# Two residual blocks over 16 images: the second image's group average in PSUM bank 2, an image of the first pair turned by TensorE, and the results of the last two slots in banks 0 and 1

## The chip, the cores and the metric

The kernel runs on one core of a Trainium2 chip. The time is in device microseconds of one execution; the median of several runs is given.

## The reference

The input x is 16 images of 256 channels by 32 x 32 pixels (1024 tokens), float32. Two blocks follow, each on a group norm with 32 groups and no affine part:

```
h  = conv1_w . gn(x) + b1                 # 256 x 256 per token
m  = mu                                   # 256 x 32, l2-normed columns
3 rounds:  z = softmax_k(h^T m)           # 1024 x 32 per image
           m = l2norm(h . z / (1e-6 + sum_n z))
x1 = x + bn0(conv2_w . relu(m z^T))
theta, phi, g = three 128 x 256 convs of gn(x1)
y  = (theta^T phi / 1024) . g             # no softmax, so associative
out = x1 + bn1(w_w . y + w_b)
```

As the second block has no softmax, phi and g are first multiplied to a 128 x 128 map, and that map, theta's weights, w_w and the residual are folded into one 256 x 256 matrix per image ("the map a"), which is applied to the normed x1.

## The kernel before

**Tiling.** Channels lie on the 128 partitions (two tiles), tokens along the free dimension. Images go in pairs; pair e has its expectation rounds ("em") for both images at once. Operands of products are split into two half-precision parts, hi and lo, and each product is made of three: hi x hi, hi x lo, lo x hi. For the first product of a round the image is also needed with tokens on partitions; the copies xth and xtl are made from xh and xl by DMA transposes on SyncE's queue (`turn_x`, L326).

**Slots.** The program of each engine is written out by hand as slots t = -1 to 9. Slot t runs, interleaved: the group norm of pair g = t+1 (gn), the three rounds of pair t (em), the rebuilding, conv2 and second norm of images a = 2t-2 and b = 2t-1 (cv), and the maps and results of images p = 2t-3 and a-2 (lp), q = 2t-5 (lq). Slot -1 has only gn, slot 7 no gn, slot 8 neither gn nor em, slot 9 only lp and lq. The order within a slot is that of the source on each engine, and each engine takes its list strictly in order; between engines there are semaphores. `act_out(l, "out2")` is the count that ScalarE reaches when it has copied the third of four results of image l out of PSUM (`finish`, L493), `vec_gn2(c, "grp")` the one when VectorE has read the group average of image c (gm, L857).

**PSUM.** There are eight banks. Bank 0 holds logits and softmax, bank 1 the small products of the rounds, 2 and 3 conv2, 4 and 5 the rebuilt image and phi/g, 7 small things. Bank 6 holds three things in turn: the result (`result`, four per image, 128 x 512), the group average of x1 (`average_x1`, L1395) and the map a (`apply_theta`). In slots 8 and 9 some results go to bank 2.

**The end of a slot** on TensorE is `g_phi(a)`, `apply_ww(a)`, `average_x1(b)`, `apply_theta(a)`, and then the next slot begins with `gather` (L1278, L1287, L1295). VectorE has in this order mat_h and mat_l (the 128 x 128 map), the last statistics of b, uu_h and uu_l (L1021, L1023: the parts of the map times w_w), gm and four more small operations of the group norm (L857 to L864), then `map_sum(a)` (L1030, tmp_w), then the next slot's `mean_mass` (L913). GpSimd takes the root of the variance (L407), ScalarE norms image b with it (L543).

**The first pair** (slot -1): ScalarE norms and halves columns 0 to 639 of the four tiles, VectorE the other 384 (L749 to L756), GpSimd makes the lo part x_l of the first 640 (L434). Then come the logits (first hi parts, from L1263 on also lo), the softmax (L889, L891, the exponential L458 on ScalarE, L896, L900, the hi part z L467), and the gather.

Of the kernel before, what the change touches and what calls it, by code (L numbers as in the profile page):

```python
# [31 lines left out]
P = 128  # L32
CT = 2
# [14 lines left out]
FIRST = 640  # L48
TINY = 2.0 ** -60
# [50 lines left out]
def build(nc, x_dram, pack_dram, out_dram):  # L100
    B = x_dram.shape[0]
    with ExitStack() as ctx:
# [110 lines left out]
        g2_ps = ps[:, 6, 0:CT * 2 * SUBS]  # L213
# [25 lines left out]
        def next_names(r):  # L239
# [36 lines left out]
        act_w = steps("act_w", ["rsqrt", "csqrt"])  # L276
        pe_w = steps("pe_w", ["mp0"])
        vec_w = steps("vec_w", [
            "rv0", "rv1", "cv0", "cv1",
            "w1h", "w1l", "muh", "mul", "b1h", "b1l", "b1reph", "b1repl", "mphi", "mplo", "bmhi", "bmlo",  # L280
            "sum0", "sum1", "sum2", "sum3",
            "xs0", "xs1", "xs2", "xs3", "xh0", "xh1", "xh2", "xh3", "xl0", "xl1", "xl2", "xl3",
            "ident16", "w1th", "w1tl", "b1s",
# [27 lines left out]
        def _(sp):  # L311
# [38 lines left out]
            def slot(t, em, cv, lp, lq, gn, more):  # L350
# [7 lines left out]
                if gn:  # L358
                    turn_x(t + 1, 0)
                    turn_x(t + 1, 1)  # L360
# [30 lines left out]
        def _(pool):  # L391
# [24 lines left out]
            def slot(t, em, cv, lp, lq, gn):  # L416
# [3 lines left out]
                if gn:  # L420
# [6 lines left out]
                    for k in range(PC):  # L427
# [5 lines left out]
                        n = N if em else FIRST  # L433
# [11 lines left out]
        def _(act):  # L445
# [106 lines left out]

            def slot(t, em, cv, lp, lq, gn):
# [9 lines left out]
                if lq:  # L563
                    finish(q, 1, t - 3, 3, 6 if em else 2)
                if lp and not cv:
                    x1_hi(p, 1, 0)
                    norm_x1(p, 1, 1)
                    x1_hi(p, 1, 1)
                    finish(a - 2, 0, t - 2, 0)
                    finish(a - 2, 0, t - 2, 1, 2)  # L570
# [5 lines left out]
                if lp and cv:  # L576
                    finish(a - 2, 0, t - 2, 0)
# [37 lines left out]
                if lp and cv:  # L615
                    finish(a - 2, 0, t - 2, 1)
                    finish(a - 2, 0, t - 2, 2)
                if first:

                    for k in range(PC):  # L620
                        norm_x(g, k, FIRST)
                        x_hi(g, k, FIRST)
                if gn and not first:
                    norm_x(g, 0)
                if lp:
                    pg_hi(p, 3)
                if lp and not cv:
                    finish(a - 2, 0, t - 2, 2)
                    finish(a - 2, 0, t - 2, 3, 2)
# [8 lines left out]
                if lp and cv:  # L638
                    finish(a - 2, 0, t - 2, 3)
# [27 lines left out]
                if lp:  # L667
                    finish(p, 1, t - 2, 0)
# [16 lines left out]
                if lp and not gn:  # L685
                    finish(p, 1, t - 2, 1, 6 if cv else 2)
                if lp:
                    finish(p, 1, t - 2, 2)
                if lp and not cv:
                    finish(p, 1, t - 2, 3, 2)  # L690
# [7 lines left out]
        def _(dve):  # L698
# [6 lines left out]
            def first_weights():  # L705
# [14 lines left out]
                for i in range(2):  # L720
                    nc.vector.tensor_copy(b1rep[i][:, :, :], b1pair[i][:, :].unsqueeze(2).to_broadcast([P, CT, P])
                                          ).then_inc(vec_w.sem, 1)

# [8 lines left out]
            def second_weights():  # L732
                nc.vector.tensor_copy(ident16[:, :], ident).then_inc(vec_w.sem, 1)
# [11 lines left out]
            def first_x():  # L745
# [109 lines left out]
            def group_x1(c):  # L855
                dve.wait_ge(*pe_gn2(c, "avg"))
                nc.vector.tensor_reduce(gm2[:, :, :].rearrange("p c s -> p (c s)"),  # L857
                                        g2_ps.rearrange("p (c s) -> p c s", s=SUBS), AX_X,
# [363 lines left out]
        def _(pe):  # L1222
# [44 lines left out]

            def gather(e, r):

                soft, hi = (vec_em, act_em) if r else (vec_s0, act_s0)  # L1270
                for i in range(PAIR):
                    if r == 0:
                        pe.wait_ge(xtl_turned[i], (e + 1) * 16 * CT)
# [6 lines left out]
                if r == 0:  # L1280
                    for i in range(PAIR):
                        pe.wait_ge(xth_turned[i], (e + 1) * 16 * CT)
# [57 lines left out]
            def transpose_z(e, i, cv):  # L1340

                pe.wait_ge(*vec_em(e, "zdup"))
                if not exists(e - 1):
                    pe.wait_ge(*vec_w(0, "ident16"))
# [45 lines left out]
            def average_x1(c, free):  # L1390
# [4 lines left out]
                nc.tensor.matmul(g2_ps, group, mv2[:, :, :, :].rearrange("p c s j -> p (c s j)"),  # L1395
# [98 lines left out]
            def slot(t, em, cv, lp, lq, gn):  # L1494
# [7 lines left out]
                if lq and not em:  # L1502

                    result(q, 1, 3, vec_x1(p, "x1_2"), 2)
                if lp and not cv:
                    result(a - 2, 0, 0, None)
                    result(a - 2, 0, 1, act_out(q, "out3"), 2)
# [7 lines left out]
                if lp and cv:  # L1515
                    result(a - 2, 0, 0, act_out(q, "out3") if lq and em else None)
# [19 lines left out]
                if lp and cv:  # L1536
                    result(a - 2, 0, 1, act_out(a - 2, "out0"))
# [17 lines left out]
                if lp and cv:  # L1555
                    result(a - 2, 0, 2, act_out(a - 2, "out1"))
# [8 lines left out]
                if lp and cv and not em:  # L1565
                    result(a - 2, 0, 3, act_out(a - 2, "out2"))
# [114 lines left out]
```

## Time and profile before

| | us |
|---|---|
| median of 3 runs | 646.36 (645.28 to 646.94) |
| the profiled execution | 646.62 |
| its span, first to last instruction | 644.8 |
| TensorE (PE) busy | 528.8, 82% |
| VectorE (DVE) busy | 488.7, 76% |
| ScalarE (ACT) busy | 377.0, 58% |
| GpSimd (POOL) busy | 158.8, 25% |

The profile is one execution. Busy times of different engines overlap, so they don't add up to the span. PEld is TensorE's loading of weights, which runs beside its products. In a timeline each row is an instruction, or equal ones in a row, with its start and its duration, and in brackets the engine's idle time ahead of it and whose end released it; TensorE's products are pipelined, so one row's start plus its duration overlaps the next row. The chain is followed back from the last instruction, at each step to what released it. DVE names such as "tmp_w" are the kernel's tensors.

### The profile page before, as it was taken

What the parts mean: (1) busy time and instruction counts of PE and PEld (TensorE: products, weight loads), DVE (VectorE), ACT (ScalarE), POOL (GpSimd) and SP (SyncE); (2) the same over time, 40 slices, a digit from 0 to 9 for tenths busy, and PEclk for the clock granted to TensorE, in tenths of its full rate; (3) what the DMA queues carried; (4) which work ended last, traced back from release to release, by engine and by line L of the source; (5) the groups of instructions that cost most, each with busy time, mean ns of one, the idle gap of its engine ahead of it and who ended that gap; (6) DMA issues with size and microseconds to landing.
All of it is one profiled execution on the core that took longest, in us unless ns stands there. A gap on an engine that the chain in (4) does not pass through costs nothing.

```text
span 644.8 us, 19365 instructions
## 1 busy us (share of the span) xinstructions
PE 528.8 (82%) x8202; PEld 378.0 (59%) x8202; DVE 488.7 (76%) x1313; ACT 377.0 (58%) x596; POOL 158.8 (25%) x99
## 2 busy tenths in 40 slices
PE   0254547686999989998989899989999899889876
PEld 0144544455666757666667667666766667545543
DVE  5657758867778887888887897888788878776732
ACT  4424624673678648863887377847786523655452
POOL 0600410062304411350217020612053200330230
PEclk9999978779899999999999999999999999999999
DMA  6660092239005920495038601880077004111012
GB/s 271 105 223 2 8 227 97 67 66 262 4 1 161 252 82 3 165 170 193 3 126 166 235 2 48 209 271 3 2 212 183 2 3 165 66 66 67 22 78 99
DMA packets 81270, 70.63 MB, mean 110 GB/s; under 512 B 68640, under 2 KB 68640, under 8 KB 81056
## 3 DMA queue, kind: packets, MB, share of 16 engines
q1 hardware_dynamic: 81184, 69.39, 38.4%
q8 instruction: 65, 1.06, 0.7%
q14 instruction: 21, 0.17, 0.1%
HBM read 35.83 MB, written 16.78 MB: 82 GB/s over the span
## 4 chain that ended last, share of the span: by engine, by line
PE 50%; DVE 34%; ACT 6%; issue 4%; POOL 2%; DMA 1%; SPq 1%; POOLq 0%; ACTq 0%
PE ps L1228 21%; PE ps L1234 11%; PE ps L1295 6%; DVE st L821 4%; PE ps L1278 3%; DVE pg_l L1013 3%; DVE ps L891 3%; DVE ps L900 3%; DVE esum L896 3%; DVE lmax L889 2%; PE ps L1287 2%; ACT ps L458 2%; PE ps L1320 2%; PE ps L1371 2%; DVE rec_l L994 1%
## 5 line engine op out<-in xcount | busy, mean ns | idle before, releaser
L434 POOL TENSOR_TENSOR x_l<-xs,x_h 128x1024 f16<-128x1024 f32 (+1 forms) x32 | 69.1, 2172 | 75.7 <-ACT x_h L530 75.7
L413 POOL TENSOR_TENSOR x_l<-x,x_h 128x1024 f16<-128x1024 f32 x32 | 69.4, 2175 | 73.1 <-ACT x_h L551 72.2
L1013 DVE SCALAR_TENSOR_TENSOR pg_l<-ps,pg_h 128x512 f16<-128x512 f32 x64 | 43.4, 678 | 24.4 <-ACT pg_h L483 24.4
L1228 PE MATMUL ps<-wpg_l,x_h 128*128 128x256 f16 x256 | 59.4, 273 | 0.0
L1228 PE MATMUL ps<-wpg_h,x_h 128*128 128x256 f16 x256 | 59.4, 273 | 0.0
L483 ACT ACTIVATE pg_h<-ps 128x512 f16<-128x512 f32 x64 | 37.4, 595 | 35.3 <-PE ps L1234 35.3
L407 POOL TENSOR_TENSOR gscale<-gv,minus_half 128x2 f32<-128x2 f32 x16 | 11.1, 696 | 161.8 <-DVE mshift L864 161.8
L1228 PE MATMUL ps<-x_h,a_h 128*128 128x512 f16 x128 | 48.7, 381 | 2.0 <-DVE a_h L1036 2.0
L1228 PE MATMUL ps<-mp_h,x_h 128*128 128x32 f16 x768 | 42.1, 179 | 10.1 <-ACT x_h L530 8.7
L1228 PE MATMUL ps<-rec_h,w2t_h 128*128 128x512 f16 x128 | 49.6, 388 | 0.0
L1228 PE MATMUL ps<-rec_h,w2t_l 128*128 128x512 f16 x128 | 49.5, 387 | 0.0
L1228 PEld LDWEIGHTS ps<-mp_h,x_h 128*128 128x128 f16 x768 | 40.5, 97 | 14.8 <-ACT x_h L530 8.8
L1228 PE MATMUL ps<-x_l,a_h 128*128 128x512 f16 x128 | 48.5, 379 | 0.0
L452 ACT ACTIVATE rec_h<-ps 128x512 f16<-128x512 f32 x64 | 35.6, 592 | 18.1 <-PE ps L1371 17.9
L426 POOL TENSOR_TENSOR gscale<-gv,minus_half 128x4 f32<-128x4 f32 x8 | 8.1, 1008 | 153.3 <-DVE gv L846 153.3
L1005 DVE SCALAR_TENSOR_TENSOR x<-ps,xres 128x512 f32<-128x512 f32 x64 | 43.2, 685 | 2.9 <-PE ps L1234 2.5
L994 DVE SCALAR_TENSOR_TENSOR rec_l<-ps,rec_h 128x512 f16<-128x512 f32 x64 | 42.1, 681 | 1.2 <-ACT rec_h L452 1.2
L522 ACT ACTIVATE xs<-image,gshift,gscale 128x1024 f32<-128x1024 f32 (+1 forms) x32 | 37.2, 1190 | 9.9 <-DVE gshift L869 9.9
L1295 PE MATMUL ps<-zz,xt_h 128*128 128x32 f16 x1536 | 42.9, 179 | 0.0
L1278 PE MATMUL ps<-zz,xt_l 128*128 128x32 f16 x768 | 23.7, 180 | 22.1 <-ACT zz L467 21.1
L821 DVE BATCH_NORM_STATS2 st<-x 128x6 f32<-128x512 f32 x64 | 41.6, 681 | 0.0
L1295 PEld LDWEIGHTS ps<-zz,xt_h 128*128 128x128 f16 x1536 | 41.2, 98 | 0.0
(225 smaller groups left out, 1486.4 us busy)
## 6 DMA issues: line engine op xcount, KB each, us to landing
image<-x_dram SPq DMA_DIRECT2D x16, 1024.0 KB, 7.2
xres<-x_dram SPq DMA_DIRECT2D x16, 1024.0 KB, 7.6
out_dram<-pack SPq DMA_DIRECT2D x16, 512.0 KB, 6.6
out_dram<-ob SPq DMA_DIRECT2D x16, 512.0 KB, 7.4
pack<-pack_dram SPq DMA_DIRECT2D x1, 1280.0 KB, 11.7
pack<-pack_dram SPq DMA_DIRECT2D x1, 939.0 KB, 4.7
xt_h<-x_h SPq DMA_TRANSPOSE x32, 4.0
xt_l<-x_l SPq DMA_TRANSPOSE x32, 3.4
```

The costliest lines, as they stand in the source:

```text
L413: nc.gpsimd.tensor_tensor(x1l[:, i, ct, :], x1[:, i, ct, :], x1h[:, i, ct, :], ALU.subtract).then_inc(pool_gn2.sem, 1)
L434: nc.gpsimd.tensor_tensor(xl[:, k, 0:n], xs[:, k, 0:n], xh[:, k, 0:n], ALU.subtract).then_inc(pool_gn1.sem, 1)
L483: nc.scalar.activation(ph[:, 2 * j:2 * j + 2, :].rearrange("p t c -> p (t c)"), ps[:, 4 + j % 2, :], ACT.Copy, scale=S_PHI / (S_XN * S_W)) ...
L522: nc.scalar.activation(xs[:, k, 0:n], x[:, k, 0:n], ACT.Identity, bias=gshift1[:, k:k + 1], scale=gscale1[:, k:k + 1]).then_inc(act_gn1.se ...
L821: nc.vector.bn_stats(st2[:, ct, h, :], x1[:, i, ct, h * HALF:(h + 1) * HALF]).then_inc(vec_gn2.sem, 1)
L994: nc.vector.scalar_tensor_tensor(rl[:, ct, h * HALF:(h + 1) * HALF], ps[:, 4 + j % 2, :], 0.0, rh[:, ct, h * HALF:(h + 1) * HALF], ALU.max ...
L1005: nc.vector.scalar_tensor_tensor(x1[:, i, ot, h * HALF:(h + 1) * HALF], ps[:, 2 + j % 2, :], 1.0 / (S_M * S_Z * S_W2), xres[:, CT * i + ot ...
L1013: nc.vector.scalar_tensor_tensor(pl[:, 2 * j:2 * j + 2, :].rearrange("p t c -> p (t c)"), ps[:, 4 + j % 2, :], S_PHI / (S_XN * S_W), ph[:, ...
L1228: nc.tensor.matmul(out, p, q, start=start and i == j == 0, stop=False, skip_group_check=True)
L1234: last = nc.tensor.matmul(out, p, q, start=False, stop=i == len(terms) - 1, skip_group_check=True)
L1278: nc.tensor.matmul(v_ps[:, ct, i, :], xtl[:, CT * i + ct, tile, :], zz[:, i, tile, 0, :], start=i == tile == ct == 0, stop=False, skip_gro ...
L1295: last = nc.tensor.matmul(v_ps[:, ct, i, :], xth[:, CT * i + ct, tile, :], zz[:, i, tile, q, :], start=False, stop=tile == NT - 1 and q == ...
```

## The change

1. `average_x1` writes bank 6 for image a and bank 2 for image b. The average of b no longer waits for a result to be copied out, and `apply_theta(a)` waits for the copying of out2 instead of the reading of b's average; conv2 of the next slot (bank 2) waits for that reading.
2. For pair 0, image 1 is turned by TensorE: four times eight 128 x 128 transposes into banks 2 to 5, each bank copied to xth or xtl by ScalarE, ahead of the first exponential in its list; the four DMA transposes of that image go. For this, `ident16` is made earlier. In slot -1, GpSimd's x_l now covers columns 0 to 511 and VectorE's 512 to 1023, with a wait for ScalarE's x_h, piece by piece.
3. In slots 8 and 9 the results alternate between banks 1 and 0; each waits for the copying of the result before the last one. `average_x1(a)` in slot 8 waits for out2 of image q.

```
+LO_FIRST = 512
...
-        g2_ps = ps[:, 6, 0:CT * 2 * SUBS]
+        g2_ps = [ps[:, bank, 0:CT * 2 * SUBS] for bank in (6, 2)]
...
                 if gn:
                     turn_x(t + 1, 0)
-                    turn_x(t + 1, 1)
+                    if em:
+                        turn_x(t + 1, 1)
...
-                        n = N if em else FIRST
+                        n = N if em else LO_FIRST
                         nc.gpsimd.tensor_tensor(xl[:, k, 0:n], xs[:, k, 0:n], xh[:, k, 0:n],
...
+            def copy_turned(name, dst, bank):
+
+                act.wait_ge(*pe_w(0, name))
+                nc.scalar.activation(dst.rearrange("p t k -> p (t k)"), ps[:, bank, :].bitcast(F16),
+                                     ACT.Copy).then_inc(act_w.sem, 1)
...
                 if lq:
-                    finish(q, 1, t - 3, 3, 6 if em else 2)
+                    finish(q, 1, t - 3, 3, 6 if em else 0)
...
                 if lp and cv:
-                    finish(a - 2, 0, t - 2, 0)
+                    finish(a - 2, 0, t - 2, 0, 6 if em else 1)
...
                         norm_x(g, k, FIRST)
                         x_hi(g, k, FIRST)
+                    for k in range(CT, PC):
+                        copy_turned(f"turnh{k}", xth[:, k, :, :], k)
+                    for k in range(CT, PC):
+                        copy_turned(f"turnl{k}", xtl[:, k, :, :], 2 + k)
...
                 for k in range(PC):
                     dve.wait_ge(*vec_w(0, f"xh{k}"))
-                    nc.vector.tensor_tensor(xl[:, k, FIRST:N], xs[:, k, FIRST:N], xh[:, k, FIRST:N],
+                    dve.wait_ge(*act_xh(0, f"xh{k}"))
+                    nc.vector.tensor_tensor(xl[:, k, LO_FIRST:N], xs[:, k, LO_FIRST:N], xh[:, k, LO_FIRST:N],
                                             ALU.subtract).then_inc(vec_w.sem, 1)
...
+            def turned(e, i, by_dma, by_act):
+
+                if e == 0 and i == 1:
+                    pe.wait_ge(*act_w(0, by_act))
+                else:
+                    pe.wait_ge(by_dma[i], (e + 1 - i) * 16 * CT)
+
+            def turn_first(src, k, part, bank):
+
+                if part == "h":
+                    pe.wait_ge(*act_xh(0, f"xh{k}"))
+                else:
+                    pe.wait_ge(*pool_gn1(0, f"xl{k}"))
+                pe.wait_ge(*vec_w(0, f"x{part}{k}"))
+                for tile in range(NT):
+                    last = nc.tensor.transpose(ps[:, bank, :].bitcast(F16)[:, tile * P:(tile + 1) * P],
+                                               src[:, k, tile * P:(tile + 1) * P], ident16[:, :])
+                last.then_inc(pe_w.sem, 1)
...
                 if cv:
-                    if not em:
-                        pe.wait_ge(*act_out(q, "out3"))
-                    conv2(a, 0, vec_x1(a - 1, "x1_2") if exists(a - 1) else None)
+                    conv2(a, 0, vec_gn2(a - 1, "grp") if exists(a - 1) else None)
...
                 if lp:
-                    apply_theta(p, vec_gn2(a, "grp") if cv else act_out(p - 1, "out3"))
+                    apply_theta(p, vec_gn2(a, "grp") if cv else vec_l1(p - 1, "af1"))
...
+                if gn and not em:
+                    for k in range(CT, PC):
+                        turn_first(xh, k, "h", k)
                 if gn:
                     round_logits(g, 0)
+                if gn and not em:
+                    for k in range(CT, PC):
+                        turn_first(xl, k, "l", 2 + k)
...
                 if lp and not cv:
 
-                    result(p, 1, 1, act_out(p - 1, "out3"), 2)
-                    result(p, 1, 2, act_out(p, "out0"))
-                    result(p, 1, 3, act_out(p, "out1"), 2)
+                    result(p, 1, 1, act_out(p - 1, "out3"), 0)
+                    result(p, 1, 2, act_out(p, "out0"), 1)
+                    result(p, 1, 3, act_out(p, "out1"), 0)
                 if cv:
                     apply_ww(a)
-                    average_x1(b, act_out(p, "out2") if lp else vec_gn2(a, "grp"))
+                    average_x1(b, None)
                 if cv:
-                    apply_theta(a, vec_gn2(b, "grp"))
+                    apply_theta(a, (act_out(p, "out2") if em else vec_l1(p, "af1")) if lp else vec_gn2(a, "grp"))
```

## Rows read from the trace of the kernel before

**Rows 1.** The page: TensorE's busy time; the chain that ended last, by engine.
```profile
PE 528.8 (82%) x8202; PEld 378.0 (59%) x8202; DVE 488.7 (76%) x1313; ACT 377.0 (58%) x596; POOL 158.8 (25%) x99
...
PE 50%; DVE 34%; ACT 6%; issue 4%; POOL 2%; DMA 1%; SPq 1%; POOLq 0%; ACTq 0%
```

**Rows 2.** The list of waits: us in total, times, longest.
```profile
PEld ps L1228 <- DVE gm L857: 5.4, 8, 0.8
```

**Rows 3.** Timeline of VectorE, end of slot 4: start, us, [idle before <- releaser].
```profile
365.21 0.42 DVE L1021 TENSOR_SCALAR uu_h<-ps 128x256 f16<-128x256 f32 x1
365.67 0.42 DVE L1023 SCALAR_TENSOR_TENSOR uu_l<-ps,uu_h 128x256 f16<-128x256 f32 x1
...
367.10 0.87 DVE L1030 SCALAR_TENSOR_TENSOR tmp_w<-ident,diag,ps 128x256 f32<-128x256 f32 x2 [0.27 <-PE ps L1234]
...
368.52 0.23 DVE L913 TENSOR_SCALAR mass<-ps 128x64 f32<-128x64 f32 x1 [0.55 <-PE ps L1287]
```

**Rows 4.** Timeline of TensorE, the same boundary.
```profile
366.23 0.28 PE L1228 MATMUL ps<-uu_h,wth_h 128*128 128x256 f16 x1 [0.69 <-DVE gm L857]
...
366.68 0.38 PE L1234 MATMUL ps<-uu_l,wth_h 128*128 128x256 f16 x2
...
367.05 0.95 PE L1278 MATMUL ps<-zz,xt_l 128*128 128x32 f16 x32
```

**Rows 5.** Timeline of ScalarE, the same boundary: two results copied out.
```profile
362.14 0.69 ACT L493 ACTIVATE ob<-ps,bias 128x512 f32<-128x512 f32 x1 [0.70 <-PE ps L1234]
...
371.41 0.69 ACT L493 ACTIVATE ob<-ps,bias 128x512 f32<-128x512 f32 x1 [2.22 <-PE ps L1234]
```

**Rows 6.** The chain, end of slot 1: start, us, what.
```profile
161.16 1.04 PE ps L1228 x4
```

**Rows 7.** ScalarE, TensorE, GpSimd, ends of slots 7 and 8 (timelines).
```profile
570.99 0.67 ACT L493 ACTIVATE ob<-ps,bias 128x512 f32<-128x512 f32 x1
...
572.92 0.39 PE L1371 MATMUL ps<-zt,mt 128*128 128x512 f16 x1 [0.79 <-DVE rec_l L994]
...
614.95 0.69 POOL L407 TENSOR_TENSOR gscale<-gv,minus_half 128x2 f32<-128x2 f32 x1 [13.43 <-DVE mshift L864]
...
621.17 0.38 PE L1421 MATMUL ps<-brow,sixteens 128*128 128x512 f16 x1 [1.78 <-ACT x_h L551]
```

**Rows 8.** The first pair: groups by line, timelines; turns and copies from later slots.
```profile
L434 POOL TENSOR_TENSOR x_l<-xs,x_h x4: 1392/1620/4562, 19.2 to 26.9; 128x640 f16<-128x640 f32 x4
...
L756 DVE TENSOR_TENSOR x_l<-xs,x_h x4: 552/552/553, 20.1 to 21.5; 128x384 f16<-128x384 f32 x4
...
28.31 0.61 PE L1263 MATMUL ps<-brow_m,quarters 128*128 128x512 f16 x1 [2.52 <-POOL x_l L434]
28.71 1.06 PE L1234 MATMUL ps<-mp_h,x_l 128*128 128x32 f16 x32
...
31.27 0.58 ACT L458 ACTIVATE ps<-ps 128x512 f32<-128x512 f32 x1 [7.42 <-DVE ps L891]
...
34.37 0.59 PE L1278 MATMUL ps<-zz,xt_l 128*128 128x32 f16 x16 [4.60 <-ACT zz L467]
...
35.91 0.61 PE L1278 MATMUL ps<-zz,xt_l 128*128 128x32 f16 x16 [0.96 <-DMA xt_l<-x_l]
...
L657 ACT ACTIVATE zt<-ps x16: 1018/1023/1024, 79.5 to 548.5; 128x1024 f16<-128x1024 f16 x16
...
343.75 0.45 PE ps L1349 x8
```

**Rows 9.** Timelines of GpSimd and VectorE in slot 8.
```profile
597.12 4.40 POOL L413 TENSOR_TENSOR x_l<-x,x_h 128x1024 f16<-128x1024 f32 x2 [2.81 <-ACT x_h L551]
...
597.69 0.87 DVE L1030 SCALAR_TENSOR_TENSOR tmp_w<-ident,diag,ps 128x256 f32<-128x256 f32 x2
```

**Rows 10.** The core's span and mean clock; the page's granted clock, 40 slices, tenths.
```profile
core 0: 644.8 us, clock 0.976
...
PEclk9999978779899999999999999999999999999999
```

More of the change, by code:

```diff
@@ L722, in first_weights @@
                                           ).then_inc(vec_w.sem, 1)
+                nc.vector.tensor_copy(ident16[:, :], ident).then_inc(vec_w.sem, 1)
                 dve.wait_ge(*pe_w(0, "mp0"))
@@ L1342, in transpose_z @@
                 pe.wait_ge(*vec_em(e, "zdup"))
-                if not exists(e - 1):
-                    pe.wait_ge(*vec_w(0, "ident16"))
                 if cv:
@@ L1502, in slot @@
                 if lq and not em:
-                    result(q, 1, 3, vec_x1(p, "x1_2"), 2)
+                    result(q, 1, 3, act_out(q, "out1"), 0)
                 if lp and not cv:
-                    result(a - 2, 0, 0, None)
-                    result(a - 2, 0, 1, act_out(q, "out3"), 2)
+                    result(a - 2, 0, 0, act_out(q, "out2"), 1)
+                    result(a - 2, 0, 1, act_out(q, "out3"), 0)
                 if cv:
@@ L1515, in slot @@
                 if lp and cv:
-                    result(a - 2, 0, 0, act_out(q, "out3") if lq and em else None)
+                    if em:
+                        result(a - 2, 0, 0, act_out(q, "out3") if lq else None)
+                    else:
+                        result(a - 2, 0, 0, act_out(q, "out2"), 1)
                 if em:
@@ L1536, in slot @@
                 if lp and cv:
-                    result(a - 2, 0, 1, act_out(a - 2, "out0"))
+                    result(a - 2, 0, 1, *((act_out(a - 2, "out0"), 6) if em else (act_out(q, "out3"), 0)))
                 if lp:
@@ L1555, in slot @@
                 if lp and cv:
-                    result(a - 2, 0, 2, act_out(a - 2, "out1"))
+                    result(a - 2, 0, 2, *((act_out(a - 2, "out1"), 6) if em else (act_out(a - 2, "out0"), 1)))
                 if em:
@@ L1565, in slot @@
                 if lp and cv and not em:
-                    result(a - 2, 0, 3, act_out(a - 2, "out2"))
+                    result(a - 2, 0, 3, act_out(a - 2, "out1"), 0)
                 if cv:
@@ L1571, in slot @@
                 if lp and not cv:
-                    result(a - 2, 0, 2, act_out(a - 2, "out0"))
+                    result(a - 2, 0, 2, act_out(a - 2, "out0"), 1)
                 if lp:
@@ L1576, in slot @@
                 if lp and not cv:
-                    result(a - 2, 0, 3, act_out(a - 2, "out1"), 2)
+                    result(a - 2, 0, 3, act_out(a - 2, "out1"), 0)
                 if cv:
-                    average_x1(a, act_out(a - 2, "out3") if lp else None)
+                    average_x1(a, act_out(a - 2 if em else q, "out3" if em else "out2") if lp else None)
                     rebuild(b, 1, 2, None)
@@ L1600, in slot @@
                     conv2(b, 3, None)
+                if gn and not em:
+                    for k in range(CT, PC):
+                        turn_first(xh, k, "h", k)
                 if gn:
                     round_logits(g, 0)
+                if gn and not em:
+                    for k in range(CT, PC):
+                        turn_first(xl, k, "l", 2 + k)
                 if lp:
-                    result(p, 1, 0, None)
+                    result(p, 1, 0, *((None, 6) if em else (act_out(a - 2, "out2"), 1)))
                 if cv:
@@ L1619, in slot @@
                 if lp and not gn and cv:
-                    result(p, 1, 1, act_out(p, "out0"))
+                    result(p, 1, 1, *((act_out(p, "out0"), 6) if em else (act_out(a - 2, "out3"), 0)))
                 if cv:
```

41 lines of the change are left out of this document (20 added, 21 removed).

## The prediction

> **What bounds the kernel now.** I read the page first, then the list of who waited for whom, then the chain of waits, and the timelines only where the chain crosses code that the change touches. The page shows TensorE busy 82% of the span, and a chain that ended last of which half is TensorE and a third VectorE [rows 1]. So no engine is the bound by itself: the work is handed back and forth between the two, and an idle time counts only where the chain runs through it. The list of waits has one entry that the change aims at: TensorE idle eight times, 5.4 us in all, until VectorE has reduced the group average of image b (gm, L857), each time ahead of apply_theta [rows 2]. The timeline of one such place shows that the chain does run through it. VectorE makes uu_h, uu_l, then gm; only then does TensorE start apply_theta (366.23), and the next slot's gather (L1278) begins at 367.05 right behind it [rows 3, 4]. The gather is what VectorE's next mean_mass waits for (0.55 us idle, 368.52) [rows 3]. Five boundaries look alike to 0.02 us (slots 2 to 6, 68.1 us apart); slot 1 is the same at a lower clock; slots 7 and 8 end differently.
>
> **Part 1, the average in bank 2 (every slot with conv).** Now the average of image b and apply_theta(a) share bank 6, so apply_theta must wait until gm has been read. After, apply_theta needs only uu_h, uu_l and out2 of the previous image. uu_h ends at 365.21 + 0.42 = 365.63; TensorE starts some 0.06 us after its operand (gm's end to 366.23 shows that), so at 365.69. Its four first products take 366.68 - 366.23 = 0.45 us, to 366.14, and uu_l is there at 365.67 + 0.42 + 0.06 = 366.15. The second half therefore starts at 366.15 in place of 366.68: 0.53 us earlier, and the gather with it [rows 3, 4]. What becomes late next? VectorE still does the whole group arithmetic, to 366.83 (map_sum's 367.10 less the 0.27 that it then idled), and goes on with map_sum, 0.87 us, at once; it is free by 367.73 (pieces overlap a little), and mean_mass will be wanted at 368.52 - 0.53 = 367.99, so 0.26 us of cover are left [rows 3]. ScalarE's first result of the new slot has 2.22 us of idle time ahead of it, so its unmoved norm of image b does not bind [rows 5]. The added wait on out2 stood one instruction earlier before (at the average); behind it on TensorE now queue apply_theta and the gather, but out2's activation is over at 362.83, 2.9 us ahead [rows 5]. The average itself gains nothing: VectorE takes gm only behind uu_l. conv2's new wait (the average of the slot before read out) is met many us earlier: nothing.
>
> Slot 1 runs apply_theta at the low clock: the same four products take 1.04 us there [rows 6], so uu_l is no longer what the second half waits for, and the whole move of the start counts: 366.23 - 365.69 = 0.54 us, taken over from the boundary above.
>
> Slots 7 and 8 have the same TensorE wait, but the chain leaves through ScalarE. At the end of slot 7, TensorE's next stall is for rec_l at 572.92, which comes from a ScalarE activation at 570.99 that stands behind the norm of image b. At the end of slot 8, the root on GpSimd at 614.95 and the hi part on ScalarE lead to TensorE's start at 621.17 after 1.78 us idle [rows 7]. Both start from gm, and gm stays behind uu_l on VectorE. I count zero for both; if TensorE's earlier start did count there, it would be another 2 x 0.53 us.
>
> Sum of part 1: 5 x 0.53 + 0.54 = 3.2 us.
>
> **Part 2, the first pair.** TensorE turns image 1 of pair 0 (32 transposes), ScalarE copies four banks out, and four of eight transposing DMAs go. Before, the first gather stops 0.96 us for the last of them: its first half starts at 34.37, its second at 35.91, and the second half takes 0.61, so it is done at 36.52 [rows 8]. The eight transposes of a bank follow each other within 0.45 us, a copy of 128x1024 takes 1.02 us [rows 8]. The h turns stand ahead of the first logits, but the second half of these waits until 28.31 for GpSimd's x_l anyway, and TensorE is idle 2.52 us there, so they are hidden, and so are their copies. The l turns stand behind the logits and their copies stand **ahead of the exponential** in ScalarE's queue. That is the price: with the logits' end at T (28.71 + 1.06 = 29.77 before), the exponential started at T + 1.50 (31.27). After, the turns are done at T + 0.5 and T + 0.95, the two copies run from T + 0.55 to about T + 2.5. The exponential comes 0.95 us later. From it to the gather are 34.37 - 31.27 = 3.10 us, and the gather's two halves, now unbroken, take about 1.05: done at T + 6.6, thus with an unchanged T at 36.4, as good as before.
>
> What remains is whether T moves. x_l is split at 512 in place of 640: GpSimd's share shrinks by a fifth, VectorE's pieces grow from 0.55 to an estimated 0.69 us. GpSimd's four pieces took 1.39 us at best, but 4.56 at worst, while VectorE worked beside it without a break [rows 8]. Shrunk to 1.39 x 512 / 640 = 1.11, and with VectorE's piece k now waiting for ScalarE's x_h of that piece, which opens gaps, GpSimd starts earlier; but VectorE's pieces and its weights then fall between GpSimd's. Bounds for the last piece's end: at the best 4 x 1.11 behind the moment when VectorE first pauses (about 20.8: its first piece starts at 20.1) and one VectorE piece of 0.69 for each of three interruptions, near 27.3; at the worst as now, or 0.5 later if one weight conversion gets in between. I take 0.4 earlier: nearer to the present value, as the sum of both engines' work barely changes. So part 2 gives 0.5 us, bounds -0.4 and 1.2.
>
> The Trainium skill has a rule that speaks against this part: its page SBUF — State Buffer (Who interferes with whom) says that VectorE with two SBUF inputs and GpSimd share one port pair as an exclusive lock, so that the second to issue blocks fully. The 4.56 us against 1.39 agree [rows 8]. By that rule moved columns only change who holds the pair, part 2 would give 0.1 and the sum 3.3 us instead of 3.7.
>
> **Part 3, alternating banks in the last two slots.** It frees results from waiting for the copy two before. TensorE's stalls in these slots are for rec_l, x_h, x_l and the map a_h (the first two in [rows 7]); none is for a result's bank. I cost it at nothing. ident16, made earlier on VectorE, lies under TensorE's first products: nothing.
>
> **Sum.** 3.2 + 0.5 = 3.7 us. The profiled execution took 646.62 us (span 644.8), so 642.9 by it; it lies 0.26 above the median of 646.36, from which I predict **642.6 us**.
>
> **The rivals.**
> (a) VectorE becomes what is late at the boundary. Map_sum now runs while GpSimd takes the root of image b; if it were held up for that 0.69 us [rows 7] from 366.85 on, it would end at 368.4, mean_mass would come only 0.07 us earlier, and five boundaries would give 0.4 instead of 2.65: 645.0 from the median, within noise of no change. Against it: map_sum took 0.87 us also in the midst of a GpSimd subtraction [rows 9]. Chance 0.10.
> (b) The tail gains too: slots 7 and 8 add 1.06 us, 641.5. Against it speak the ScalarE stretches above. Chance 0.10.
> (c) Slower: the clock. The mean of 0.976 over 644.8 us [rows 10] means 2 x 0.024 x 644.8 = 31 us at 1.2 GHz, all of it in slices 6 to 11 of 40, ahead of 180 us, where TensorE has long idle stretches. The start and slot 1 shift by half a us, and which stretches fall to 1.2 GHz may shift with them. At that level the same products take about twice as long (1.04 against 0.45) [rows 4, 6], so a TensorE-bound stretch costs half its length: it takes 7.4 more us at 1.2 GHz to cancel the gain, 11.3 to make the kernel measurably slower; with 13 it would be 649. For it: such stretches exist right there. Against it: idle times in front of the falls don't grow. Chance 0.05.
> (d) The change does not do what it says: apply_theta still starts behind gm, because TensorE's own queue or out2 holds it. Then part 2 alone is left: 645.9. Against it, out2 is early and uu_h stands ahead of gm on VectorE [rows 3, 5]. Chance 0.05.
>
> **How the numbers follow.** Forecast 0.70, (a) 0.10, (b) 0.10, (c) 0.05, (d) 0.05. The measurement can tell about 0.3% from no change, 1.9 us. The forecast and (b) are faster by more than that, (a) and (d) are not, (c) is slower: faster 0.80, same 0.14, slower 0.06. The forecast's own range is 641.6 to 643.8 from part 2's bounds and a little noise; it is stretched over (b) below and most of the way to (a) above: 641.0 to 644.8.
>
> **What would show it.** The wait of TensorE for gm vanishes from the list; boundaries from 2 to 6 lie 67.5 instead of 68.1 us apart; the L1030 group no longer waits for TensorE; the first exponential comes later after the logits, but the gather runs unbroken. The forecast is wrong if the boundaries keep 68.1 us, or if VectorE's mean_mass no longer waits for TensorE and is late itself, or if the clock's mean falls.

## The result, and the profile after

The changed kernel takes **643.39 us** (median; 641.67 to 645.25), the kernel before in the same comparison 646.36 (644.13 to 648.82). The ratio is 0.9956, with an interval of 0.9947 to 0.9966: 3.0 us or 0.44% faster. Forecast were 642.6 and a range of 641.0 to 644.8. Direction and size hold; the two terms of the sum don't, as what follows shows: part 1 was to give 3.2 us and part 2 0.5, and it is part 2 that carries the gain.

The profiled execution took 642.76 us, with a span of 640.9 and a mean granted clock of 0.939 (before: [rows 10]). These lines of its page answer to [rows 1] and to the clock row of [rows 10]:

```profile
PE 533.0 (83%) x8234; PEld 382.4 (60%) x8234; DVE 490.0 (76%) x1313; ACT 380.9 (59%) x600; POOL 157.0 (25%) x99
...
PEclk9965659888999999998999899999999899999999
...
PE 51%; DVE 35%; ACT 8%; issue 4%; POOL 1%; DMA 1%; POOLq 0%; ACTq 0%
```

The chain still passes between TensorE and VectorE. New are the three single eights in the clock row behind slice 10: the clock falls where it did not in [rows 10].

**The end of a slot.** This is the end of slot 5 in VectorE's timeline of the changed kernel, the counterpart of [rows 3], at a place where the clock did not fall:

```profile
429.73 0.42 DVE L1034 TENSOR_SCALAR uu_h<-ps 128x256 f16<-128x256 f32 x1
430.19 0.42 DVE L1036 SCALAR_TENSOR_TENSOR uu_l<-ps,uu_h 128x256 f16<-128x256 f32 x1
430.53 0.17 DVE L870 TENSOR_REDUCE gm<-ps 128x4 f32<-128x16 f32 x1
...
431.27 0.87 DVE L1043 SCALAR_TENSOR_TENSOR tmp_w<-ident,diag,ps 128x256 f32<-128x256 f32 x2
432.57 0.23 DVE L926 TENSOR_SCALAR mass<-ps 128x64 f32<-128x64 f32 x1 [0.43 <-PE ps L1319]
```

And TensorE's timeline there, for [rows 4]:

```profile
429.19 0.28 PE L1241 MATMUL ps<-wwt_h,mat_h 128*128 128x256 f16 x1 [1.24 <-DVE mat_l L1036]
...
430.30 0.27 PE L1241 MATMUL ps<-uu_h,wth_h 128*128 128x256 f16 x1 [0.24 <-DVE uu_h L1034]
430.73 0.38 PE L1247 MATMUL ps<-uu_l,wth_h 128*128 128x256 f16 x2
431.10 0.95 PE L1310 MATMUL ps<-zz,xt_l 128*128 128x32 f16 x32
...
431.90 0.63 PE L1319 MATMUL ps<-zz,ones 128*128 128x64 f16 x16
```

`apply_theta` starts at 430.30, ahead of gm (430.53). The idle entry of [rows 2] is gone from the list of waits. Map_sum (tmp_w) no longer waits for TensorE, and the mass sum still does (it idles 0.43 us for L1319), so VectorE is not late. The start of the mass sum minus the start of uu_h is 432.57 - 429.73 = 2.84 us here and 368.52 - 365.21 = 3.31 in [rows 3]: 0.47 less.

**But the clock falls at other slot ends.** This happens at the ends of slots 3, 4 and 6. The same kernel in windows of 2 us around the end of slot 3 (busy us of each engine with instruction counts, granted clock, DMA share, GB/s), and its wait for mat_l and its gather there in TensorE's timeline:

```profile
290.00:292.00 2.00, 0.85 (x16) 0.68 (x13) 1.97 (x6) 0.24 (x1) 0.00 (x0) 1.00 1.00 342
292.00:294.00 2.00, 1.67 (x11) 1.17 (x12) 1.70 (x9) 0.00 (x0) 0.00 (x0) 0.89 0.44 178
294.00:296.00 2.00, 2.00 (x56) 1.94 (x55) 1.10 (x4) 1.00 (x3) 0.70 (x1) 0.50 0.00 0
296.00:298.00 2.00, 2.00 (x70) 1.88 (x68) 1.11 (x4) 0.61 (x1) 0.00 (x0) 0.76 0.04 8
```

```profile
292.09 0.28 PE L1241 MATMUL ps<-wwt_h,mat_h 128*128 128x256 f16 x1 [1.23 <-DVE mat_l L1036]
...
294.34 1.01 PE L1310 MATMUL ps<-zz,xt_l 128*128 128x32 f16 x32
295.19 1.01 PE L1319 MATMUL ps<-zz,ones 128*128 128x64 f16 x16
```

TensorE idles for mat_l, the granted clock goes from 1.00 to 0.50 (2.4 to 1.2 GHz), and the sixteen products of L1319 take 1.01 us in place of 0.63. What this adds up to is seen best in the start of VectorE's first mass sum of each slot (from the timelines: in slot 0, and then for slots 1 to 7 the distance from the slot before):

| kernel | first | 1 | 2 | 3 | 4 | 5 | 6 | 7 |
|---|---|---|---|---|---|---|---|---|
| before | 37.42 | 57.55 | 69.55 | 67.85 | 68.07 | 68.08 | 68.08 | 68.10 |
| after | 35.32 | 57.14 | 68.11 | 67.28 | 68.39 | 68.66 | 67.67 | 68.35 |
| part 1 alone | 37.54 | 57.14 | 68.09 | 67.29 | 68.45 | 68.75 | 67.64 | 68.50 |
| part 2 alone | 35.04 | 57.18 | 68.47 | 67.85 | 68.08 | 68.09 | 68.10 | 68.08 |
| after, filled | 35.53 | 57.87 | 68.12 | 67.28 | 67.62 | 67.63 | 67.64 | 67.63 |
| after, filled, gm wait back | 35.70 | 57.86 | 69.31 | 67.84 | 68.10 | 68.08 | 68.09 | 68.09 |

Behind slot 2 the changed kernel has three periods above 68.3, each with a fall, and two undisturbed ones of 67.28 and 67.67.

**The first pair.** The groups of the lo parts, by line, in the changed kernel (ns: least, median, most; start of the first and last), for [rows 8]:

```profile
L436 POOL TENSOR_TENSOR x_l<-xs,x_h x4: 1601/1602/2575, 19.2 to 24.9; 128x512 f16<-128x512 f32 x4
...
L769 DVE TENSOR_TENSOR x_l<-xs,x_h x4: 683/1493/1516, 20.1 to 24.0; 128x512 f16<-128x512 f32 x4
```

Then TensorE's timeline, and below it ScalarE's:

```profile
22.36 1.03 PE L1296 MATMUL ps<-ident,x_h 128*128 128x128 f16 x8 [7.11 <-DVE x_l L769]
23.95 1.03 PE L1296 MATMUL ps<-ident,x_h 128*128 128x128 f16 x8 [0.55 <-ACT x_h L532]
...
26.95 1.02 PE L1247 MATMUL ps<-mp_h,x_l 128*128 128x32 f16 x32
27.82 1.05 PE L1296 MATMUL ps<-ident,x_l 128*128 128x128 f16 x16
...
33.41 1.01 PE L1310 MATMUL ps<-zz,xt_l 128*128 128x32 f16 x32 [4.54 <-ACT zz L469]
```

```profile
28.46 1.94 ACT L558 ACTIVATE xt_l<-ps 128x1024 f16<-128x1024 f16 x2 [2.42 <-PE ps L1296]
30.29 0.60 ACT L460 ACTIVATE ps<-ps 128x512 f32<-128x512 f32 x1
```

GpSimd's worst piece is 2.58 us where it was 4.56, its last ends near 26.5 instead of 28.3, the logits end at 26.95 + 1.02 = 27.97 instead of 29.77. The gather runs unbroken, and the first mass sum comes 2.1 us earlier.

**Slots 7 and 8.** TensorE's timeline at the two places of [rows 7]:

```profile
569.19 0.39 PE L1401 MATMUL ps<-zt,mt 128*128 128x512 f16 x1 [1.26 <-DVE rec_l L1007]
...
617.19 0.38 PE L1451 MATMUL ps<-brow,sixteens 128*128 128x512 f16 x1 [1.79 <-ACT x_h L553]
```

The earlier start of slot 7 is spent in waiting for rec_l (1.26 in place of 0.79), and the wait at the end of slot 8 is the same. What apply_theta gains there is lost before that product: from one to the other are 7.29 us (609.90 to 617.19), and were 6.84 (614.33 to 621.17).

### The profile page after: what moved, and what is told of

Same layout as the page of the kernel before. It is cut to its first block, busy times and chain, and to the rows that moved or that the text cites. A ratio compares the mean times of both kernels' runs of the same rounds, so it can differ in the third digit from the quotient of the medians.

```text
span 640.9 us, 19426 instructions
## 1 busy us (share of the span) xinstructions
PE 533.0 (83%) x8234; PEld 382.4 (60%) x8234; DVE 490.0 (76%) x1313; ACT 380.9 (59%) x600; POOL 157.0 (25%) x99
## 3 DMA queue, kind: packets, MB, share of 16 engines
q8 instruction: 65, 1.06, 0.7%
## 4 chain that ended last, share of the span: by engine, by line
PE 51%; DVE 35%; ACT 8%; issue 4%; POOL 1%; DMA 1%; POOLq 0%; ACTq 0%
PE ps L1241 22%; PE ps L1247 11%; PE ps L1327 6%; DVE st L834 4%; PE ps L1310 3%; DVE pg_l L1026 3%; DVE ps L913 3%; DVE esum L909 3%; DVE ps L904 3%; DVE lmax L902 2%; PE ps L1319 2%; ACT ps L460 2%; PE ps L1401 2%; PE ps L1352 1%; DVE rec_l L1007 1%
## 5 line engine op out<-in xcount | busy, mean ns | idle before, releaser
L436 POOL TENSOR_TENSOR x_l<-xs,x_h 128x1024 f16<-128x1024 f32 (+1 forms) x32 | 67.2, 2115 | 75.7 <-ACT x_h L532 75.7
```

The lines of the kernel that those rows point to most:

```text
L436: nc.gpsimd.tensor_tensor(xl[:, k, 0:n], xs[:, k, 0:n], xh[:, k, 0:n], ALU.subtract).then_inc(pool_gn1.sem, 1)
```

## The experiments

Two theories stood against each other. **A**: each part does what the prediction said. **B**: part 1's gain is taken back by the clock, and part 2 makes the time.

**One part at a time.** Part 1 alone is, on the kernel before, the change of `g2_ps`, of the waits of conv2 and of one result in bank 2 in the last slots, and of the two waits below:

```
-                    average_x1(b, act_out(p, "out2") if lp else vec_gn2(a, "grp"))
+                    average_x1(b, None)
...
-                    apply_theta(a, vec_gn2(b, "grp"))
+                    apply_theta(a, act_out(p, "out2") if lp else vec_gn2(a, "grp"))
```

> The kernel before with part 1 alone (average of image b in bank 2, apply_theta(a) freed from it); slots 8 and 9 keep their banks 6 and 2. Theory A (the wait is on the chain): TensorE's wait for gm is gone, boundaries without a fall of the clock are 0.46 us shorter, as in the changed kernel's trace; six of them are 2.8 us, less some 0.8 for each boundary where the clock falls to 1.2 GHz: 643.6 to 645.5. Theory B (the gain of the change is all in the first pair, and what a boundary gains the clock takes back): 646.0 to 646.4. The start up to 95 us is that of the kernel before in both.

Measured: 646.28 us, ratio 0.9991 (0.9976 to 1.0005). TensorE's wait for gm is gone, and the time with it is not.

Part 2 alone is the turning, its copies and the split at 512, and part 3 alone the banks of the last two slots (as in the diff above):

> The kernel before with part 2 alone (image 1 of pair 0 turned by TensorE, x_l split at 512, ident16 earlier). My prediction's term: 0.5 us, 645.9. Theory A from the changed kernel's trace: logits end 1.8 us earlier, the first mass sum 2.1, the end of slot 0 2.8 us earlier: 643.6; boundaries unchanged at 68.1 us and TensorE's wait for gm still eight times. Theory B (the clock, which falls from 30 us on in the changed kernel's record, takes it back): no faster than 645.9.

> The kernel before with part 3 alone (results of slots 8 and 9 in banks 1 and 0; the average of b still in bank 6). Prediction: nothing, 646.4 within 0.3 us, since no stall of TensorE in these slots is for a result's bank. Rival: TensorE's two stalls for a copied result ahead of the average go and the end comes about 1 us earlier, 645.4.

Measured: part 2 alone 643.88 us, ratio 0.9949 (0.993 to 0.9968); part 3 alone 646.2, ratio 0.9997 (0.9981 to 1.0014). So part 2 by itself gives what the whole change gives, and part 3 nothing, as forecast. The granted clock in the page of part 1 alone:

```profile
PEclk9986669879999999998999899999999899999999
```

The same row of part 2 alone:

```profile
PEclk9965658788999999999999999999999999999999
```

And of part 3 alone:

```profile
PEclk9997669888899989998999899999999999999999
```

Part 1 alone shows the same three falls behind slice 10 as the changed kernel; its undisturbed periods are 67.29 and 67.64. Part 2 alone keeps the periods of 68.1 us and has no fall there. Part 3 alone has the old slot end and nevertheless falls at four of them, the ends of slots 2 to 5: the sixteen products of L1287 take 1.01, 1.01, 1.01 and 0.96 us there and not 0.63 (the fourth fall is too short to show in the row). So the fall is not peculiar to part 1. Of two executions with the old slot end, the kernel before has none behind slot 1, and part 3 alone has four.

**What makes part 2's gain.** The first run has the turning products by themselves, with their results unused and the DMAs kept:

```
+                if gn and not em:
+                    for k in range(CT, PC):
+                        turn_first(xh, k, "h", k)
                 if gn:
                     round_logits(g, 0)
```

(and the same for the l turns behind the logits.)

> The kernel before, plus the 32 transposes of the first pair on TensorE, which nobody copies or reads; the DMA transposes stay, x_l stays split at 640. Theory A (the turns keep TensorE busier, so that its products at 35 to 45 us run at a higher clock): the first u and norm of slot 0 come some 0.7 us earlier relative to the first mass sum (the four 128x64 products of L1320 take 0.5 instead of 1.13 us), and the granted clock's record falls already near 31 us instead of 88. Theory B (the turns are without effect on the clock): the same as before, 646.4, record from 88 us on.

Measured: 646.72 us, ratio 0.9994 (0.9977 to 1.0011). More work for TensorE ahead of the logits does not give the gain by itself: the interval leaves 1.5 us at most, and the first mass sum of the profiled execution comes 0.8 us earlier (36.58). The next run puts the split back and keeps the new order of waits:

```
-LO_FIRST = 512
+LO_FIRST = 640
```

> The changed kernel with x_l split at 640 columns again (GpSimd 640, VectorE 384); the turns and their copies stay. Theory A (the split is what moves the first logits' end from 29.8 to 28.0 us): GpSimd's last x_l ends near 28.3 again, the logits' end at 29.8, and 1.5 to 1.8 us of the gain are gone: 645.0. Theory B (the turns, or the new wait of VectorE, moved it): logits' end stays near 28.0 to 28.5 and the time near 643.4.

Measured: 643.08 us, ratio 0.9956 (0.9941 to 0.997). The logits end at 28.31 us: of the 1.8 us by which T (the logits' end, as in the prediction) moved, the split gives 0.34. The rest is left to what this kernel shares with the changed one and before_turns does not. VectorE's lo parts in its timeline:

```profile
19.98 0.55 DVE L769 TENSOR_TENSOR x_l<-xs,x_h 128x384 f16<-128x384 f32 x1
20.71 4.84 DVE L769 TENSOR_TENSOR x_l<-xs,x_h 128x384 f16<-128x384 f32 x3 [0.18 <-ACT x_h L532]
```

The pieces are as large as in [rows 8], but VectorE now waits for ScalarE's x_h ahead of its second one. GpSimd's first piece takes 2.68 us (19.10 to 21.78) where it took 4.56, and VectorE's last three take 4.84 in place of 1.49. The other things that this kernel shares with the changed one come later: ScalarE's first copy of a turned bank starts at 23.67. So the wait is the likely cause, by elimination; no run has the wait alone. The last run moves the second of the two l copies that stand ahead of the exponential behind it:

```
-                    for k in range(CT, PC):
-                        copy_turned(f"turnl{k}", xtl[:, k, :, :], 2 + k)
+                    copy_turned("turnl2", xtl[:, 2, :, :], 4)
...
+                if first:
+                    copy_turned("turnl3", xtl[:, 3, :, :], 5)
```

> The changed kernel with the last of the four copies of turned tiles behind the first exponential on ScalarE, instead of both l copies ahead of it. By my term (the exponential starts 0.95 us late behind the copies): the first mass sum 0.9 us earlier and the time about 0.9 lower, 642.5. Rival: the clock takes what is gained in slot 0, as TensorE's products lie at 1.2 GHz there anyway, and the time is 643.4 within 0.4.

Measured: 642.28 us, ratio 0.9942 (0.9924 to 0.996), and the first mass sum at 33.93, 1.4 us earlier than in the changed kernel's profile. The gather starts 1.06 us earlier (32.35 and 33.41), 0.21 of it from an earlier T; the rest fits what the prediction put on the copies. The gain in the whole time (1.1 us by the medians) is not clear of the intervals.

**What the falls cost.** The idle time for mat_l is filled with products that nobody reads:

```
+                if cv and lp and gn:
+                    pe.wait_ge(*vec_s0(g, "zlo0"))
+                    for n in range(5):
+                        nc.tensor.matmul(ps[:, 0, :], ones16[:, :], w2t[0][:, :, :].rearrange("p c o -> p (c o)"),
+                                         start=True, stop=True, skip_group_check=True)
                 if cv:
                     apply_ww(a)
```

> The changed kernel, plus five products of 512 columns on TensorE (ones by conv2's weights into bank 0, read by nobody) ahead of apply_ww(a) at the ends of slots 2 to 6, where TensorE idles 1.23 us for mat_l. Theory A (part 1 saves 0.46 us at each boundary, but the clock falls to 1.2 GHz behind this idle time in some of them and takes 0.8 to 1.1 us each): no fall from 180 us on, every boundary period 67.6 to 67.7 us; the three falls of the profiled run are saved, so about 2 us faster than the changed kernel, 641.3, and the runs lie closer together. Theory B (falls come from elsewhere, or the fill costs more than it keeps): same as the changed kernel or slower, 643.4 to 645.

The second kernel has the same products and part 1's gain taken away, by the old wait:

```
+                    pe.wait_ge(*vec_gn2(b, "grp"))
                     apply_theta(a, ...)
```

> As after_fill, but apply_theta(a) waits for gm of image b again, as before the change: part 1 undone where the clock cannot fall. Theory A: 0.46 us more at six boundaries, about 2.5 us slower than after_fill, 643.9; TensorE's wait for gm is back, periods 68.1. Theory B (part 1 is worth nothing, as part1_only's time suggests): the same as after_fill within 0.6 us.

Measured: 639.92 us, ratio 0.9907 (0.9886 to 0.9927), and 644.25, ratio 0.9963 (0.9946 to 0.998). The first one's clock row and its slot end in TensorE's timeline:

```profile
PEclk9956659889999999999999999999999999999999
```

```profile
360.67 0.28 PE L1241 MATMUL ps<-wwt_h,mat_h 128*128 128x256 f16 x1 [0.16 <-DVE mat_l L1036]
...
361.78 0.27 PE L1241 MATMUL ps<-uu_h,wth_h 128*128 128x256 f16 x1 [0.24 <-DVE uu_h L1034]
```

The slot end of the second one, in the same view:

```profile
363.05 0.28 PE L1241 MATMUL ps<-wwt_h,mat_h 128*128 128x256 f16 x1 [0.15 <-DVE mat_l L1036]
...
364.61 0.28 PE L1241 MATMUL ps<-uu_h,wth_h 128*128 128x256 f16 x1 [0.69 <-DVE gm L870]
```

With the idle time for mat_l down from 1.24 to 0.16, no fall is left from slot 2 to slot 7, and all late periods are 67.63 us, against 68.09 with the old wait. Where no fall is left, part 1 is worth 0.46 us at each of these slot ends. In all the two kernels differ by 3.6 us (0.9963 less 0.9907, times 646.7). The profiles put 2.4 of it into the periods 3 to 7 and 1.2 into period 2 (68.12 and 69.31), which also varies with the old wait in place: 69.55 in the kernel before, 68.33 in part 3 alone. Against the changed kernel the products save 3.5 us by the medians, and the three falls of its profile explain 2.5 of them.

The same products on the kernel before, and on part 1 alone:

> The kernel before, with five unused products of 512 columns ahead of apply_ww(a) in the slots where TensorE idles for mat_l. Theory A (the clock falls behind that idle, and part 1 alone brings them about at nearly every boundary of the second half, while the kernel before has them in some executions only): the profile shows no fall behind slot 1, slot periods 68.08 us, and a time near 646.0, that is at most 0.6 below the kernel before, with less spread than it. Theory B (the filling makes any version faster, for another reason than a fall): about 3.5 us less, 643, as it gave the changed kernel.

> Part 1 alone, with the same five unused products. Part 1 alone took 646.28. Theory A (part 1 gains 0.46 us at each of some six boundaries and a bit in slot 1, and gives it back in clock falls): periods of 67.6 us, no fall behind slot 1, and 642.5 to 643.3. Theory B (part 1 gives nothing but what a fall or its absence gives any version): 646, level with the kernel before with the same products.

Measured: 645.4 us, ratio 0.9999 (0.9984 to 1.0013), and 643.22, ratio 0.9964 (0.9951 to 0.9977). From slot 4 to slot 7 the periods are 68.08 to 68.09 and 67.62 to 67.63 us, and no fall is left in them. So the products by themselves make nothing faster: the kernel before gains nothing from them (though its times spread as widely as ever, 644.37 to 648.32, against the expectation). Its profiled execution is the slowest of them and has a fall elsewhere, in slot 7: the granted clock of 552 to 560 us is 0.83 and not 1.00, and that slot's mat_h starts 1.65 us later than in the kernel before (567.56 and 565.91), where slot 7's first mass sums were 0.09 us apart. Part 1 is worth 0.0035 or 2.3 us with them, and 0.0009 or 0.6 without, which can't be told from nothing. Theory B stands for part 1.

**The two cures together, and the early clock.** The later copy and the filling products in one kernel:

> The changed kernel with both cures: the last copy of the turned lo parts behind the first exponential, and the five unused products. The two alone took 642.28 and 639.92 where the changed kernel took 643.39. If they add (one acts in the first 35 us, the other behind 160 us): 638.8, range 638.3 to 639.3, the first mass sum at 33.9 and periods of 67.6 us. If the earlier exponential merely moved the early clock's change: 639.9.

Measured: 640.0 us, ratio 0.9917 (0.9898 to 0.9935). They don't add in the median: it is what the rival forecast (639.9) and not the sum (638.8). Yet in the profiled execution every first mass sum from slot 0 to slot 7 stands 1.5 to 1.6 us ahead of the filled kernel's (33.97 and 497.69 against 35.53 and 499.32). With six runs each, and executions that differ by 3 us, this stays open. The last kernel adds products to slot 0 of this one, where the clock is low longest:

```
+            def early(e, n):
+                if e == 0:
+                    for _ in range(n):
+                        nc.tensor.matmul(ps[:, 2, :], ident16[:, :], w1[0][:, :, :].rearrange("p c o -> p (c o)"),
+                                         start=True, stop=True, skip_group_check=True)
...
+                early(e, 10)      # gather, ahead of its first wait
+                early(e, 2)       # apply_w1 and square_norms
+                early(e, 5)       # next_bases
+                early(e, 12)      # transpose_m
```

> The kernel with both cures, and in slot 0 unused products of 512 columns ahead of each of TensorE's waits: 10 ahead of the gather, 5 ahead of next_bases, 2 each ahead of apply_w1 and square_norms, 12 ahead of the turned bases. They cost nothing where they end within the idle time (10 last 2.1 us at the high level and 4.3 at the low one, the idle time is 4.5 to 5.6). Theory A (slot 0 runs at the low clock because TensorE idles so much there, and that is the largest loss left): the products on the chain of slot 0, some 8.5 us a round over three rounds at the low level, halve: up to 12 us, a time between 628 and 636, slot 1's first mass sum at 80 to 87 in place of 91.8. Theory B (what holds the clock down there is not the idle time): the first mass sum of slot 1 stays at 91.8 or comes up to 2 later, and 640 to 642.

Measured: **636.36 us**, ratio 0.9847 (0.9822 to 0.9871), 1.5% faster than the kernel before and the best of all. The time lies just above theory A's range. Slot 1's first mass sum is at 88.61, later than theory A's 80 to 87 and 3.2 us earlier than without these products (91.81). From 40 to 60 us the windows of the kernel without and then of the one with them read:

```profile
40.00:60.00 20.00, 10.18 (x245) 9.28 (x245) 14.80 (x43) 9.96 (x20) 0.00 (x0) 0.59 0.01 2
```

```profile
40.00:60.00 20.00, 13.31 (x268) 9.02 (x269) 16.02 (x48) 8.95 (x18) 1.01 (x1) 0.91 0.01 2
```

The clock is granted 0.91 in place of 0.59. Why it gives 3 us by slot 1 and not 12 is shown in part by the gather of round 1, in TensorE's timeline with the products of slot 0:

```profile
51.73 0.63 PE L1330 MATMUL ps<-zz,ones 128*128 128x64 f16 x16
52.19 1.76 PE L1338 MATMUL ps<-zz,xt_h 128*128 128x32 f16 x64
```

and in the same view of the filled kernel without them, in round 2:

```profile
74.40 1.01 PE L1319 MATMUL ps<-zz,ones 128*128 128x64 f16 x16
75.22 1.89 PE L1327 MATMUL ps<-zz,xt_h 128*128 128x32 f16 x64
```

The products of 64 columns take 0.63 instead of 1.01, those of 32 columns 1.76 instead of 1.89: the narrow ones hardly feel the clock.

## Why the prediction came out so

**Part 1's mechanism was right, its size nearly so.** TensorE's wait for gm went, apply_theta starts behind uu_h, map_sum waits for nothing, VectorE is not late (rival (a) fell), out2 holds nothing (rival (d) fell). A slot end gains 0.46 and not 0.53 us: the start lies 0.14 us behind uu_h's end in the chain of waits (430.16 to 430.30), where the step "starts some 0.06 us after its operand" had been read from gm.

**The step that failed for part 1 is the sum "5 x 0.53 + 0.54".** It took over five boundaries from an execution in which none of them had a fall, and counted that as the kernel's nature. Part 1 alone measured 0.6 us, which can't be told from nothing, and 2.3 to 3.6 where the falls were filled away. Rival (c) named the mechanism, with a chance of 0.05, but looked for it "ahead of 180 us", and against it set that "idle times in front of the falls don't grow". They don't: the idle time for mat_l is 1.24 us with the change, and was the same in the kernel before, here at the end of slot 4:

```profile
364.68 0.28 PE L1228 MATMUL ps<-wwt_h,mat_h 128*128 128x256 f16 x1 [1.24 <-DVE mat_l L1023]
```

The falls came behind it all the same, at three of five places. In the table a period with a fall is 0.7 to 1.0 us longer than an undisturbed one, more than the 0.46 that the place gains. Why part 1 makes a fall likelier than the old slot end is not settled; shown is only that with the idle time filled, these falls and the loss are gone.

**Part 2 was mis-sized, 0.5 us for 2.7.** The failing term is T. "I take 0.4 earlier" chose near to the present because "the sum of both engines' work barely changes", and the best end of the bounds, near 27.3 for GpSimd's last piece, assumed pieces of 1.11 us. It ended near 26.5, with pieces of 1.6 and 2.58: that bound put a GpSimd piece and a VectorE piece one behind the other (1.11 + 0.69 = 1.80 us), and the two together took 1.56 (GpSimd's last three start at 21.77, 23.33 and 24.89). The sum of work was the wrong measure: before, VectorE's four pieces and the weight conversions behind them ran in one stretch, and GpSimd's first piece lasted 4.56 us beside them. Now VectorE's pieces are the long ones (1.49 us for 512 columns, where 384 took 0.55) and GpSimd's flow between them. Nothing in the chain waits for VectorE's pieces as long as GpSimd is the last, so who is held up decides.

The page SBUF — State Buffer of the Trainium skill (Who interferes with whom) says that the engine which issues first holds the shared ports and the other blocks; the stretched pieces of both engines agree with it. The 0.1 us that the prediction drew from it is contradicted by the 1.8 us of T: who holds the pair was itself worth the time.

The other terms of part 2 held. The exponential starts T + 2.32 (30.29) in place of T + 1.50, 0.82 later where 0.95 was forecast, and taking one copy away brings the first mass sum 1.4 us forward. The gather ends its two halves at 33.41 + 1.01 = 34.42, T + 6.45 for the forecast T + 6.6. The eight turns ahead of the logits took 1.03 us and not 0.45, and their cover was only just long enough: the hi products are issued up to 26.50 and GpSimd's last piece ends at 26.49. Of the 3.8 us by which part 2 alone leads from slot 2 on in its profile, 2.4 stand at the first mass sum, 0.4 come in slot 0 and 1.1 in slot 1. That last one varies without part 2 too: the same period is 69.55 us in the kernel before and 68.33 in part 3 alone. The medians say 2.7.

**Slots 7 and 8 and part 3 at nothing** were right, and for the reasons given: what TensorE gained at its start there, 0.47 and 0.45 us, went into later waits, so rival (b) fell.

**The reading of the clock was wrong.** "31 us at 1.2 GHz" came from a mean in which the kernel before reads 1.00 until 88 us. The chain of waits of that kernel shows otherwise, in the first line from slot 0 and in the second from slot 4:

```profile
36.52 0.85 PE ps L1287 x16
...
318.20 0.47 PE ps L1287 x16
```

while the windows of the stretch that follows the first line show a full clock:

```profile
40.00:60.00 20.00, 9.78 (x245) 8.79 (x244) 14.47 (x42) 9.31 (x19) 0.00 (x0) 1.00 0.16 63
60.00:80.00 20.00, 10.84 (x261) 9.86 (x261) 13.61 (x40) 11.46 (x15) 6.76 (x4) 1.00 0.01 2
```

TensorE is as busy there as the changed kernel in its recorded 0.6. So slot 0 ran at the low clock in both kernels, and the record of one begins at a later fall. The mean went from 0.976 to 0.939 almost wholly by that: from 30 to 88 us it reads 1.00 in the one and 0.62 in the other. The three falls at the slot ends are a loss, but a small part of it (0.96 from 290 to 380 us and 0.94 from 490 to 520). The test that the prediction set, to be wrong "if the clock's mean falls", was therefore void.

In sum the time came out 0.8 us above the forecast because a gain of 3.2 that was mostly lost and a gain of 0.5 that was five times as large nearly made the same total. That the total fits is luck.

## What to carry to other kernels

A wait that is taken away counts only if the engine behind it keeps its clock: look at the granted clock right behind the idle times next to the one you remove, in more than one execution, and try what unused products in the remaining idle time do; here they turned 643.39 into 639.92, and in the kernel with the later copy a second set in slot 0 turned 640.0 into 636.36. When two engines slow each other, don't add up their work: ask which of them the chain waits for, and give that one the gaps. Undo a change part by part even when the total agrees with the forecast.

## What the runs showed of the hardware

- An idle time of TensorE of 1.24 us is followed by a fall from 2.4 to 1.2 GHz in some executions and places and not in others (in the changed kernel at three of five slot ends, in the kernel before at none of the same five). Five products of 512 columns in it left no fall at those slot ends in six profiled kernels.
- Products of 32 columns follow each other at 27.0 ns at the low clock ((1.89 - 0.19) / 63) and at 25.1 at the high one ((1.76 - 0.18) / 63); a slot of such products gains little by the clock. The page TensorE: Matmul & The Clock Gate (Wait — 56ns, not 53.3ns?) of the Trainium skill has a floor of about 25 ns from start to start however few columns there are, and the trace agrees.
- In these profiles the granted clock reads full from the start until its first recorded fall, whatever the products' durations say (in the kernel before 1.00 up to 88 us, with 1.01 us against 0.63 for sixteen products of 64 columns).
- A subtraction of 512 columns took VectorE 0.68 us at the least, and 1.49 in the middle of GpSimd's.
- Executions of one kernel spread by 3 to 5 us here (644.13 to 648.82 for the kernel before). What sets that spread is not settled: filling the slot ends did not narrow it. Two things are seen to differ between profiles: a fall in slot 7 (1.65 us) and the second period of the table with the old wait (68.33 to 69.55).
